# Streaming 32 columns instead of 8 in the small products of a GRU scan

**Trace summary.** One profiled execution on the slowest core, in us unless ns is written; L12 is line 12 of the kernel. 1 busy time (PEld: TensorE's weight loads), 2 busy tenths in 40 slices (PEclk: granted clock), 3 DMA queues, 4 the chain that ended last, 5 costly groups with the idle time before them and its releaser, 6 DMA issues. The chain is left out here.

```text
span 6042.4 us, 207375 instructions
## 1 busy us (share of the span) xinstructions
PE 5046.0 (84%) x84926; PEld 4254.2 (70%) x84934; DVE 2507.1 (41%) x13890; ACT 1592.6 (26%) x9158; POOL 609.9 (10%) x593
## 2 busy tenths in 40 slices
PE   6774578999999999959999826995799999999566
PEld 6773157888888888858888614663689888889233
DVE  1115844443444443413444422223555555555211
ACT  2221322322223322212222101110244444444111
POOL 0000000011011011120000030003100000000154
PEclk9999655665657765677999958997555555555688
DMA  0000011233233233350000012222100000000143
GB/s 33 2 2 16 0 46 40 101 113 102 98 102 122 99 120 102 123 188 2 2 2 2 10 53 62 63 78 77 44 4 4 4 4 4 4 4 4 57 92 74
DMA packets 140977, 311.41 MB, mean 52 GB/s; under 512 B 17508, under 2 KB 109956, under 8 KB 124506
## 3 DMA queue, kind: packets, MB, share of 16 engines
q0 software_dynamic: 41856, 188.63, 9.9%
q1 hardware_dynamic: 93128, 104.96, 5.6%
q10 hardware_dynamic: 5138, 5.25, 0.2%
HBM read 238.61 MB, written 63.71 MB: 50 GB/s over the span
## 5 line engine op out<-in xcount | busy, mean ns | idle before, releaser
L319 PE MATMUL l_ifg<-l_hi,l_wp 128*128 128x8 f16 x12288 | 561.6, 169 | 38.5 <-issue 35.5
L319 PE MATMUL l_ifg<-l_lo,l_wp 128*128 128x8 f16 x12288 | 565.1, 169 | 1.7
L319 PEld LDWEIGHTS l_ifg<-l_hi,l_wp 128*128 128x128 f16 x12288 | 452.3, 105 | 137.1 <-DVE l_hi L408 95.6
L1002 PE MATMUL l_ps_h<-l_rowsT,l_wbuf 128*128 128x128 f32 x1920 | 468.7, 383 | 19.6 <-issue 15.2
L319 PEld LDWEIGHTS l_ifg<-l_lo,l_wp 128*128 128x128 f16 x12288 | 460.5, 105 | 3.1 <-DVE l_lo L413 3.0
L1012 PE MATMUL l_ps_y<-l_wbuf,l_hid 128*128 128x256 f32 x960 | 415.7, 549 | 0.0
L1002 PEld LDWEIGHTS l_ps_h<-l_rowsT,l_wbuf 128*128 128x128 f32 x1920 | 376.9, 268 | 35.4 <-issue 18.1
L362 ACT ACTIVATE l_s_if<-l_ifg 128x16 f32<-128x16 f32 x1024 | 187.4, 183 | 701.7 <-PE l_ifg L319 640.0
L1292 DVE TENSOR_TENSOR l_rh_hi<-l_r,l_ring 128x16 f16<-128x16 f32 x512 | 89.5, 175 | 592.6 <-ACT l_r L1117 590.0
L397 DVE TENSOR_TENSOR l_fc<-l_s_if,l_cell 128x8 f32<-128x8 f32 x1024 | 170.6, 167 | 391.8 <-ACT l_s_if L362 391.8
L298 PE MATMUL l_ifg<-x_T,l_wx 128*128 (+1 forms) x792 | 302.3, 487 | 21.9 <-DVE l_wx L382 21.9
(11 more groups left out here) (397 smaller groups left out, 11727.6 us busy)
## 6 DMA issues: line engine op xcount, KB each, us to landing
l2e_w<-in_L_ffn_W_dram SPq DMA_DIRECT2D x21, 1024.0 KB, 13.6
l_rows<-l_expert_in SPq DMA_DIRECT2D x120, 128.0 KB
l_expert_out<-l_y SPq DMA_DIRECT2D x120, 128.0 KB, 1.7
l3e_w<-in_L_ffn_w_dram SPq DMA_DIRECT2D x48, 256.0 KB, 3.1
expert_in<-l2r_zeros SPq DMA_DIRECT2D x1, 5124.0 KB
l2e_rows<-expert_in SPq DMA_DIRECT2D x7, 732.0 KB
expert_out<-l2e_y ACTq DMA_DIRECT2D x7, 732.0 KB
x_T<-in_xT_dram SPq DMA_DIRECT2D x1, 4096.0 KB, 12.8
```

The lines of the kernel that those rows point to most:

```text
L319: last = nc.tensor.matmul(sums(p, g, m)[:, at:at + B], wp[:, part, k, cols(g, m)], state[j][:, k], start=False, stop=True, skip_group_chec ...
L1002: last = nc.tensor.matmul(h_ps[c % 2][:, 0:P], wbuf[m % 3][:, k * H + c * P:k * H + (c + 1) * P], rowsT[:, m % 2, k, :], start=(k == 0), s ...
```

**Starting point.**

| what | value |
|---|---|
| time, median of 3 runs | 6057.39 us (6026.96 to 6062.5) |
| time of the profiled execution | 6044.29 us |
| its span | 6042.4 us |
| TensorE busy | 5046.0 us (84%) |
| granted TensorE clock, mean of the span | 0.713 of full speed |
| r*h in layer 1 (L1292), 512 times, first and last start | 801.8 us and 2535.1 us |
| TensorE products from 1510 to 2417 us | 14469 in 907 us, 16.0 per us |
| TensorE waits for rows of the experts (L991 after their DMA), whole scan | 10.1 us |

**Reference program.**

```python
def step(h, xs):                       # h: 8 x 256, 512 steps
    xzt, xrt, xht = xs
    z = jax.nn.sigmoid(xzt + h @ U_z + vz)
    r = jax.nn.sigmoid(xrt + h @ U_r + vr)
    hh = jnp.tanh(xht + r * h @ U + vh)
    h_new = (1.0 - z) * h + z * hh
    return (h_new, h_new)
...
for e in range(E):                     # experts, over the tokens of the scan
    h = jax.nn.relu(xs @ W1[e] + b1[e])
    ye = h @ W2[e] + b2[e]
```

**Change tried.** The four float16 tiles of the state get 32 columns per half in place of 8. Columns 8 to 31 are set to zero once, and VectorE still writes only the first 8. The products stream up to 32 columns (fewer in the last three of each 16 steps, where the bank's stretch of 128 columns ends), so the 24 columns behind the step's own, which are the sums of the next three steps, get zeros added.

```diff
+    WIDE = 4 * B
...
-        hi, lo, rh_hi, rh_lo = (sb(n, [P, KC, B], F16) for n in ("hi", "lo", "rh_hi", "rh_lo"))
+        hi_w, lo_w, rh_hi_w, rh_lo_w = (sb(n, [P, KC, WIDE], F16) for n in ("hi", "lo", "rh_hi", "rh_lo"))
+        hi, lo, rh_hi, rh_lo = (t[:, :, 0:B] for t in (hi_w, lo_w, rh_hi_w, rh_lo_w))
...
             def recur(g, p, at, state):
+                n = min(WIDE, COLS - at)
                 for m in range(KC):
-                    last = recurrent(nc, sums(g, p)[:, m, at:at + B], up[g], slice(m * P, (m + 1) * P), state)
+                    last = recurrent(nc, sums(g, p)[:, m, at:at + n], up[g], slice(m * P, (m + 1) * P),
+                                     state[:, :, 0:n])
...
-                        recur(0, p, at, hi)
+                        recur(0, p, at, hi_w)
...
-                        recur(2, p, at, rh_lo).then_inc(hh_pre, 1)
+                        recur(2, p, at, rh_lo_w).then_inc(hh_pre, 1)
...
-            nc.vector.memset(hi[:], 0.0).then_inc(hi_ready, 1)
-            nc.vector.memset(lo[:], 0.0).then_inc(lo_ready, 1)
+            for t in (rh_hi_w, rh_lo_w):
+                nc.vector.memset(t[:], 0.0)
+            nc.vector.memset(hi_w[:], 0.0).then_inc(hi_ready, 1)
+            nc.vector.memset(lo_w[:], 0.0).then_inc(lo_ready, 1)
```

More of the change, by code:

```diff
@@ L1060, in _ @@
                         pe.wait_ge(hi_ready, q + 1)
-                        recur(0, p, at, hi)
+                        recur(0, p, at, hi_w)
                         pe.wait_ge(lo_ready, q + 1)
-                        recur(0, p, at, lo).then_inc(r_pre, 1)
-                        recur(1, p, at, hi)
-                        recur(1, p, at, lo).then_inc(z_pre, 1)
+                        recur(0, p, at, lo_w).then_inc(r_pre, 1)
+                        recur(1, p, at, hi_w)
+                        recur(1, p, at, lo_w).then_inc(z_pre, 1)
                     ffn(slot, 2 * s)
@@ L1068, in _ @@
                         pe.wait_ge(rh_hi_ready, q + 1)
-                        recur(2, p, at, rh_hi)
+                        recur(2, p, at, rh_hi_w)
                         pe.wait_ge(rh_lo_ready, q + 1)
-                        recur(2, p, at, rh_lo).then_inc(hh_pre, 1)
+                        recur(2, p, at, rh_lo_w).then_inc(hh_pre, 1)
                     ffn(slot, 2 * s + 1)
@@ L1291, in _ @@
                         dve.wait_ge(r_done, q + 1)
-                        nc.vector.tensor_tensor(rh_hi[:], r[:], prev, ALU.mult).then_inc(rh_hi_ready, 1)
+                        nc.vector.tensor_tensor(rh_hi, r[:], prev, ALU.mult).then_inc(rh_hi_ready, 1)
                         nc.vector.tensor_tensor(rh[:], r[:], prev, ALU.mult).then_inc(rh_done, 1)
                         dve.wait_ge(rh_done, q + 1)
-                        nc.vector.tensor_tensor(rh_lo[:], rh[:], rh_hi[:], ALU.subtract).then_inc(rh_lo_ready, 1)
+                        nc.vector.tensor_tensor(rh_lo, rh[:], rh_hi, ALU.subtract).then_inc(rh_lo_ready, 1)
                     ffn(slot, 2 * s)
@@ L1302, in _ @@
                         dve.wait_ge(fresh_done, q + 1)
-                        nc.vector.tensor_tensor(hi[:], kept[:], fresh[:], ALU.add).then_inc(hi_ready, 1)
+                        nc.vector.tensor_tensor(hi, kept[:], fresh[:], ALU.add).then_inc(hi_ready, 1)
                         nc.vector.tensor_tensor(this, kept[:], fresh[:], ALU.add).then_inc(h_ready, 1)
                         dve.wait_ge(h_ready, q + 2)
-                        nc.vector.tensor_tensor(lo[:], this, hi[:], ALU.subtract).then_inc(lo_ready, 1)
+                        nc.vector.tensor_tensor(lo, this, hi, ALU.subtract).then_inc(lo_ready, 1)
                         if s1 == STEPS - 1:
```

**Estimate beforehand.** Layer 1 beside the experts was taken as bound by TensorE's queue, its time decided by the granted clock. 364 us saved, less 20 latency, 35 DMA waits and 25 relapses, left 284 us: 5773 us, range 5680 to 5890.

**Effect.** The kernel now needs 4.6% less time.

The changed kernel takes 5768.26 us (median of 4 runs, 5757.73 to 5769.48) beside 6044.54 us before (4 runs): a ratio of 0.954, 95% interval 0.951 to 0.957, so 276 us less. The forecast was 5773 us.

The account below looks back on a forecast made before the run.

Parts of the forecast that it names:

- the gain in the stretch with experts: Layer 1's scan beside the experts: 364 us less at the fast clock, 284 us after latency, waits and relapses.
- small products cost 26 ns at either clock: Layer 1's scan: eight small products take 0.21 us at 0.50, 0.20 at 1.00; pitch taken as unchanged with 32 columns.
- the stretch with experts rises to 1.00 and stays: Layer 1's scan beside the experts, about 1030 to 2535 us: added array work lifts TensorE's granted clock to 1.00.
- the bare scan without experts, stay slow: Start of layer 1's scan, before the experts join: the granted clock was expected to stay at 0.50.
- 1141 us at 1.00, at 21.1 products per us: Layer 1's scan with experts: 1505 us at 16.0 products per us becomes 1141 us, 364 us less.
- 20 us of latency: Layer 1's scan: later last results of product groups, 15 to 30 us over 512 steps, counted as 20 us lost.
- 35 us of waits for rows and weights by DMA: Stretch with experts: DMA lead is counted in steps and shrinks with them, costing 35 us.
- 25 us of relapses to 0.50: Stretch with experts: the granted clock falls back to 0.50 at times, costing 25 us.
- The way to the other side: Bare and mixed scan: clock stays 0.50, weight load not fully hidden, 79 us more, 6136 us; slower by over 1%: 0.07.

**Why the prediction was right.**

It named the cause, the size and the place. The kernel took 5768.3 us where 5773 us were forecast. That the two lie 5 us apart is partly luck: the gain in the stretch with experts was put 17 us too high, 9 us came from behind the scan, which the forecast did not count, and the kernel before has a median 13 us lower over all its runs (6044.5) than over the first three (6057.4) from which the forecast started.

**The main cause.** The small float16 products of layer 1's scan, widened from 8 to 32 columns, raised TensorE's granted clock in the 1505 us where the scan runs beside the experts from a mean of 0.64 of 2.4 GHz to 0.96. That stretch then took 1237.6 us: 267.4 of the 276.2 us saved. With the wide tiles but 8 columns streamed, clock (0.64) and time (6044 us, against 6019 us for the kernel before in the same session, ratio 1.0035, interval 0.9993 to 1.0077) stayed as they were. So it is neither the layout nor the zeros in memory. With about a third of the added columns, spread over all products (16 columns each) or put into a third of them (32 each in the hh gate, 8 in the others), clocks of 0.86 and 0.85 and times of 5827 and 5833 us followed: at nearly equal numbers of added columns (360 and 336 per step) the width of a product made no difference.

**The step that small products cost 26 ns at either clock, and keep that pitch with 32 columns: right.** Eight of them take 0.21 to 0.22 us at 0.50 and 0.20 to 0.22 us at 1.00, with 8 or with 32 columns. The added columns are free because an eight-column product leaves most of its time in the array empty: with 64 columns at 0.50 eight products follow each other in 0.42 to 0.43 us, some 53 ns each or 0.83 ns a column, so by estimate 8 columns fill 7 of the 27 ns there, and 32 columns all 27. The Trainium skill (TensorE: Matmul & The Clock Gate, Back-to-back issue gap) gives about 60 cycles at the fast clock, some 25 ns, for anything from 1 to 64 columns, for products in isolation, without the loads of their weights. Here every product has a load of its own, and at 8 and 32 columns the trace still agrees (0.20 us for eight); at 64 columns it measured 0.23 to 0.25 us for eight, 29 to 31 ns each, and the measurement decides.

**The step that the stretch with experts rises to 1.00 and stays, and that the first 64 steps, the bare scan without experts, stay slow: right, but for relapses.** The means were 0.96 and 0.54; a mean of 0.96 is 8% of the time at 0.50. The reasoning was by comparison of stretches: layer 2's scan, with fewer small products between its float32 ones, held 1.00, while TensorE in layer 1 was busy 29.87 of 30 us and yet stood at 0.50. A TensorE that the profile shows busy need not be at its fast clock. The comparison alone did not show the cause; the run with 8 columns streamed from wide tiles did.

**Where the time came out.** Not in the small products but in the float32 ones. From 0.50 to 1.00 a product of an expert's first weights (128 columns) gains 0.231 - 0.122 = 0.109 us, one of its second weights (256 columns) 0.245, a projection of the conditioning 0.10. Times 1602, 796 and 616 of them that is 175 + 195 + 62 = 432 us if all went from slow to fast. The mean duration of the first kind fell from 399 to 306 ns, between 447 ns in a slow and 294 ns in a fast stretch, so 61% of them changed sides; by the second kind (577 to 413, between 686 and 403) it is 58%. Some 60% of 432 us is 259 us. Added up from each start to the next, all float32 products of the stretch took 862 us before and 600 us after, 263 us less; the small float16 ones took 626 and 619 us.

**The terms of the sum: two were off, and offset each other in part.**
- The stretch was to take 1141 us at 1.00, at 21.1 products per us. That rate was read from one 30 us window, a dense one. The 25 windows of the kernel after that stand at 1.00 pass 20.6 products per us on average: 24118 / 20.6 = 1169 us. The gain was overstated by 28 us.
- Against it stood 20 us of latency, 35 us of waits for rows and weights by DMA and 25 us of relapses to 0.50, together 80 us. Measured: 1237.6 - 1169 = 69 us. Relapses: a mean of 0.96 means 8% of 1237.6 us, 99 us, at 0.50. In these TensorE passes about 14.6 products per us (439 in 30 us before), so they lose by estimate 99 x (1 - 14.6/20.6) = 29 us. That leaves 40 us for waits and latency. The waits for expert rows hardly grew (12.5 us where they were 10.1); the time in which TensorE had nothing under way went from 51.3 to 71.5 us, and most of these 20 us are waits for VectorE's results of the scan: for r*h 20.2 and then 32.7 us, for the new state 2.6 and then 7.8 us. So the size of the term was near, but the waits grew on the chain of the scan and not, as was said, at the DMA.
- In full, 284 us were forecast for this stretch and 267 measured. The other 9 us of the difference of the spans lie behind the scan, in work that the change does not touch, and no experiment isolates them.

**The way to the other side, a clock that stays at 0.50 and a stream that no longer hides beside the weight load, did not happen.** Neither did the clock stay at 0.50 in the mixed scan nor did a 32-column stream show beside the weight load. The second half of it is real at a greater width: at 64 columns a small product took 29 to 31 ns at 1.00 and 53 ns at 0.50, and the kernel gained 3.9% (ratio 0.961, interval 0.957 to 0.965) where 32 columns gained 4.6% (0.951 to 0.957) in a session of its own, though the clock was higher (0.99).

**What to carry to other kernels.**

When a queue of TensorE mixes many narrow products with wide float32 ones, look at the granted clock of that stretch beside its busy share: a busy engine at 0.50 can be one whose array is mostly empty. Streaming more columns, zeros that add nothing, costs almost no time as long as the pitch of the narrow products stays where it was, and can raise the clock for the wide products beside them. Where such wide products do not hold up the chain there is little to win: with 64 columns the scan without experts stood at 0.88 and was no faster than at 0.54.

**What the runs showed of the hardware that was not expected.**

The higher clock gave the bare scan, the steps without experts, next to nothing. With 64 columns it stood at 0.88 and did a step in 2.73 us (227.0 us for 83), with 32 columns at 0.54 in 2.68 us, with 8 columns at 0.51 in 2.65 us (228.2 us for 86). Part of this is the price of the wide stream: usual steps with 64 columns take 2.65 us at 1.00 and 2.95 us at 0.50. But the steps of the same kernel that stream 16 to 40 columns take 2.56 to 2.58 us at 1.00, where steps with 8 columns take 2.59 us at 0.50. The small products, 25 ns at 1.00 and 27 ns at 0.50, gain little from the clock, and the projections lie in time in which the scan's chain waits for VectorE and ScalarE.

The mean clock of the mixed stretch was not proportional to the added columns: 0.64 with none, 0.85 and 0.86 with 336 and 360 per step, 0.96 with 1008, 0.99 with 2016.

The recorded clock of the first layer, and with it the mean of the whole span, can mislead. Windows of the first layer's scan, in the kernel before and in the one with 16 columns, whose code is the same there:

```profile
60.00:500.00 440.00, 345.51 (x7565) 310.57 (x7563) 85.51 (x472) 118.22 (x916) 0.00 (x0) 1.00 0.01 2
```

```profile
60.00:500.00 440.00, 345.61 (x7558) 310.77 (x7558) 85.65 (x472) 118.37 (x916) 0.00 (x0) 0.50 0.01 2
```

One says 1.00, the other 0.50, and yet both make 458 steps in it and a float32 projection has a mean duration of 491 ns in both. The 0.50 is the one to believe: in the kernel before, a load of 128x128 float32 weights takes 312 ns there, 307 ns in the bare scan at 0.50 and 191 ns in the stretch from 1120 us at 1.00 (mean ns of one: the last number before the second bar).

```profile
L170 PEld LDWEIGHTS l_pre<-x_T,l_wx 128*128 128x128 f32 x230 | 57.8, 312 | 0.0
L936 PEld LDWEIGHTS l_ps_rh<-x_T,l_w 128*128 128x128 f32 x88 | 21.8, 307 | 0.0
L936 PEld LDWEIGHTS l_ps_rh<-x_T,l_w 128*128 128x128 f32 x12 | 2.1, 191 | 0.2
```

In runs of one kernel the recorded mean jumps with this while the time does not: of the four runs of the changed kernel three record 0.785 to 0.789 (5757.7 to 5768.5 us) and one 0.740 (5769.5 us). So the kernel with 16 columns has nearly the same mean clock over its span as the one before (0.716 and 0.713), while it is 3.4% faster. The clock has to be read by stage, and checked against the duration of a float32 product or of its weight load there.
